# Attention and the end of layer 0 cut into nine panels beside the row gathers, and layer 0's sums with the destinations as weights

## The chip, the cores and the metric

One Trainium2 chip, one core. The metric is device microseconds (us) of one execution of the whole program. The engines are named as in the profile: PE (TensorE matmul), PEld (its weight loads), DVE (VectorE), ACT (ScalarE), POOL (GpSimd) and SP (SyncE, which here only starts transfers). A group (g) is 9 tiles of 128 edges; a unit (u) is two blocks of 9 destination nodes each, and two units stand beside each group. A chunk is 128 nodes.

## The reference

Four graph layers over one graph with 3125 nodes of 64 features and 103125 edges, sorted by destination. After each layer stands the sum with its input and a layer norm.

```python
x = _layernorm(x + _L0_gnn_ref(...))   # relu((x + sum_e relu(x[src] + edge_attr)) @ W.T + b)
x = _layernorm(x + _L1_gnn_ref(...))   # attention over each node's edges, out projection, layer norm
x = _layernorm(x + _L2_gnn_ref(...))   # two weighted passes over the edges
x = _layernorm(x + _L3_gnn_ref(...))   # neighbour means, three branches, softmax over them
```

The part that the change touches is layer 1's attention:

```python
qk = x @ qk_w.T + qk_b
v = x @ v_w.T + v_b
scores = jnp.clip(jnp.sum(qk[dst] * qk[src], axis=-1) / 8, -5.0, 5.0)
e = jnp.exp(scores - seg_max[dst]);  attn = e / segment_sum(e, dst)[dst]
out = segment_sum(attn[:, None] * v[src], dst)
```

## The kernel before, in words

Setup (to 66 us) loads edges and weights, turns them, and sets a flag on the data. With the flag at its usual value the kernel works densely; `with when(eng, GENERAL)` marks a general way that is skipped here, of which each engine runs only the load of the flag and a branch.

**The build** (66 to 1090 us, `setup_and_build`) does two things side by side.

- It makes two matrices from the edges: `adj` (in `arena`, uint8), how often source node p of chunk c stands at destination d, and the weighted one, written to DRAM for layer 2. Per unit: DVE's `make` compares (L1155, L1160) and multiplies (L1164) into one-hot tiles `hot_p` and `hot_key`; ACT's `times_lo` scales six of them (L1053); PE multiplies, 6 matmuls for the counts (L1098) and 12 for the weights (L1109), each 225 columns; ACT's `take` copies the upper halves of the weights (L1046) and then the counts (L1047); DVE's `lower` subtracts to get the lower halves (L1171).
- It sums layer 0's messages. Per group: POOL issues 9 indirect transfers, one per tile, that gather 128 rows of x into `rows_b` (L229, 4 buffers, so group g + 4 waits for the addition of group g); DVE's `add_rows` adds them to the edge attributes (L1184) and `destinations` makes the one-hot of the destinations (L1176); ACT's `relu` makes the messages (L1060, L1061); PE's `sums` multiplies 9 tiles with the messages as weights (66 columns) and the 16 columns of destinations moving (L1120); DVE's `add_sums` adds three windows of 66 x 16 into `agg` (L1192), at places that it reads into registers once for four groups (L1195).

The order is written out by hand, per engine, in loops of 8 groups (`Fori`). Each engine works in its own order and waits on semaphores:

```python
# ACT per group               # DVE per group
times_lo(2 * g + 2)           make(2 * g + 2);  lower(2 * g)
take(g, 0);  relu(g)          add_rows;  destinations
times_lo(2 * g + 3)           make(2 * g + 3);  lower(2 * g + 1)
take(g, 1)                    add_sums
```

**The end of layer 0** (1095 to 1147 us, L1568 to L1660) is one block over all nodes: 25 float32 products with `w_l0` (L1572), the degrees (L1576), the layer norm (`layer_norm`, L1517 to L1529, whose operations take 128 x 1600 elements), then x turned (L1584), queries (L1588) in two float16 halves `qk_hh` and `qk_ll` (L1612, L1614, L1653) and values `v_one` (L1593, L1659).

**Attention** (`dense_attention`, 1157 to 1367 us) takes every pair of a source chunk and 512 destinations, 25 x 6 tiles of 512 columns and 25 of 128. Per tile: two score matmuls (L1301), the clip on DVE (L1361), exp on ACT (L1336), the multiplication by `adj` on DVE (L1367), and the sum over sources on PE (L1309, float32, recorded as two matmuls). ACT copies each finished block into `agg` (L1343). The block after it starts with the output projection (L1747). Layers 2 and 3 follow, and the change leaves them alone but for small operations that move into the block of L1747.

Between two blocks all engines wait for each other. Functions that end a block and hold only the general way (`ring_memsets`, `edge_pass`, `clear_pass_sems`, `attention_pass`) still cost that wait and the flag.

## Time and profile before

| | us |
|---|---|
| median of 3 runs | 1832.5 (1830.34 to 1849.16) |
| the profiled execution | 1856.55 |
| its span, first to last instruction | 1854.8 |
| build, first to last gather issue | 66 to 1084.6 |
| end of layer 0 | 1095 to 1147 |
| attention | 1157 to 1367 |
| from layer 1's projection to the end | 1368.6 to 1854.8 |

A page of the profile gives busy time by engine, the span in 40 slices (one digit each, tenths busy), and groups of instructions by line. "Idle before" is the time the engine stood still just before these instructions, with what ended it. PEclk is the granted TensorE clock, where 1.00 is 2.4 GHz and 0.5 is 1.2 GHz.

### The profile page before, as it was taken

Reading aid. Unit: us, or ns where it says so; the run is one execution under the profiler, and the core shown is the slowest. Engines: PE = TensorE matmul, PEld = TensorE weight load, DVE = VectorE, ACT = ScalarE, POOL = GpSimd, SP = SyncE. Lnnn points to the kernel's source line nnn. Section 1 sums busy time; section 2 is a strip of 40 time slices with the busy share of each in tenths; the row PEclk is TensorE's granted clock in tenths of the full one; section 3 lists DMA queues with packets and bytes.
Section 4 is the critical chain, followed back from the end, with each engine's and each line's share of the span. In section 5 each row is a group of like instructions: output and inputs, shape, how many; then the busy total and the mean of one; then the engine's idle time right before and its main releaser. Section 6 shows DMA issues by size and latency. Waiting matters only on the chain. (4 is left out here: it accounts for less than half of the span.)

```text
span 1854.8 us, 27187 instructions
## 1 busy us (share of the span) xinstructions
PE 1221.2 (66%) x7492; PEld 873.3 (47%) x7493; DVE 1020.6 (55%) x2033; ACT 763.5 (41%) x1972; POOL 854.6 (46%) x844
## 2 busy tenths in 40 slices
PE   3566666666566666566666645999973775876780
PEld 2455555555455555455555533333342554556340
DVE  5876555555555555555555524999974001005448
ACT  0566555555555555555555402445430000002560
POOL 6777777777777777777777740000000001000000
PEclk8788877777777777777777755899976886885895
DMA  4343433333333333333333300000024984850000
GB/s 84 79 109 99 104 88 86 91 87 92 91 92 91 92 91 92 91 92 91 92 91 90 90 25 2 1 1 0 1 80 161 393 339 193 349 239 0 1 0 17
DMA packets 158782, 181.20 MB, mean 98 GB/s; under 512 B 128755, under 2 KB 131170, under 8 KB 155810
## 3 DMA queue, kind: packets, MB, share of 16 engines
q1 hardware_dynamic: 129920, 151.05, 24.2%
q0 software_dynamic: 26464, 28.43, 7.1%
q14 instruction: 128, 1.05, 0.2%
q10 hardware_dynamic: 2242, 0.21, 0.1%
q8 instruction: 28, 0.46, 0.1%
HBM read 138.27 MB, written 41.35 MB: 97 GB/s over the span
## 5 line engine op out<-in xcount | busy, mean ns | idle before, releaser
L229 POOL DMA_INDIRECT rows_b<-in_x,src_idx x806 | 800.9, 994 | 254.4 <-issue 245.3
L1053 ACT ACTIVATE hot_p<-hot_p,w_lo 128x128 f16<-128x128 f16 x1056 | 327.6, 388 | 218.9 <-DVE hot_p L1155 217.8
L1120 PE MATMUL ps<-hot_dst,msg_b 128*66 128x16 f32 x1612 | 161.7, 249 | 372.5 <-ACT msg_b L1061 367.8
L1109 PE MATMUL ps<-hot_key,hot_p 128*128 128x225 f16 x2112 | 347.9, 337 | 0.0
L1120 PEld LDWEIGHTS ps<-hot_dst,msg_b 128*66 128x66 f32 x1612 | 152.8, 194 | 398.3 <-issue 383.4
L1109 PEld LDWEIGHTS ps<-hot_key,hot_p 128*128 128x128 f16 x2112 | 266.3, 126 | 54.4
L1432 PE MATMUL ps<-wm,nodes 128*128 128x288 f16 x1100 | 174.7, 328 | 102.4 <-PEq L644 53.0
L1098 PE MATMUL ps<-hot_key,hot_p 128*128 128x225 f16 x1056 | 202.6, 353 | 6.2 <-DVE hot_key L1160 6.2
L1160 DVE TENSOR_TENSOR hot_key<-iota_key,key_two 128x678 f16<-128x678 f16 x352 | 180.4, 512 | 46.0 <-DVE hot_key L1160 25.2
L1432 PEld LDWEIGHTS ps<-wm,nodes 128*128 128x128 f16 x1100 | 117.7, 108 | 159.1 <-DMA wm<-weight_matrix 54.4
L1738 POOL MEMSET agg<- 128x3328 f32 x3 | 8.6, 2871 | 374.1 <-PEq L1743 215.1
L1309 PE MATMUL ps<-sc,v_one 128*65 128x512 f32 (+1 forms) x350 | 164.5, 556 | 2.5 <-DVE sc L1367 2.5
L1060 ACT ACTIVATE msg_b<-attr_b 128x576 f32<-128x576 f32 x90 | 61.6, 684 | 252.7 <-DVE attr_b L1184 252.7
L1171 DVE TENSOR_TENSOR w_out<-ps,w_out 128x450 f16<-128x450 f32 x176 | 110.2, 626 | 92.0 <-ACT w_out L1046 90.7
L1184 DVE TENSOR_TENSOR attr_b<-attr_b,rows_b 128x576 f32<-128x576 f32 x90 | 68.2, 757 | 162.0 <-DMA rows_b<-in_x,src_idx 162.0
L1098 PEld LDWEIGHTS ps<-hot_key,hot_p 128*128 128x128 f16 x1056 | 134.1, 133 | 33.6 <-issue 6.5
L1336 ACT ACTIVATE sc<-sc 128x512 f32<-128x512 f32 (+1 forms) x175 | 102.2, 584 | 103.9 <-DVE sc L1361 102.2
L1155 DVE TENSOR_TENSOR hot_p<-iota_p,p_two 128x768 f16<-128x768 f16 x176 | 97.9, 556 | 70.1 <-issue 67.8
L1361 DVE TENSOR_SCALAR sc<-ps 128x512 f32<-128x512 f32 (+1 forms) x175 | 110.9, 633 | 14.1 <-PE ps L1301 13.9
L1367 DVE TENSOR_TENSOR sc<-sc,arena 128x512 f32<-128x512 f32 (+1 forms) x175 | 111.9, 640 | 0.0
L1164 DVE TENSOR_TENSOR hot_p<-hot_p,hi_two 128x768 f16<-128x768 f16 x176 | 98.3, 559 | 24.0 <-DVE hot_key L1160 4.9
L1418 ACT ACTIVATE agg<-ps 128x288 f32<-128x288 f32 x22 | 9.0, 410 | 231.6 <-PE ps L1432 231.6
(240 smaller groups left out, 1243.5 us busy)
## 6 DMA issues: line engine op xcount, KB each, us to landing
wm<-weight_matrix SPq DMA_DIRECT2D x22, 3600.0 KB, 12.2
weight_matrix<-w_out SPq DMA_DIRECT2D x88, 450.0 KB, 2.7
attr_b<-in_edge_attr SPq DMA_DIRECT2D x89, 288.0 KB
rows_b<-in_x,src_idx POOLq DMA_INDIRECT x806
x<-in_x SPq DMA_DIRECT2D x1, 768.0 KB
out<-x SPq DMA_DIRECT2D x2, 384.0 KB
arena<-in_src SPq DMA_DIRECT2D x1, 384.0 KB
arena<-in_dst SPq DMA_DIRECT2D x1, 384.0 KB
```

The source lines that it names most:

```text
L229: pool.indirect_dma_start(rows_b[:, g % RB, j, :], None, ins["x"], bass.IndirectOffsetOnAxis(ap=src_idx[:, t:t + 1], axis=0)).then_inc(gat ...
L1053: last = nc.scalar.activation(hot_p[:, s, 2, j, :], hot_p[:, s, 0, j, :], ACT.Copy, scale=w_lo[:, bass.ds(u * UT + j, 1)])
L1098: mm = pe.matmul(into, lhsT=hot_p[:, s, 0, i * BT + j, :], rhs=cols, start=(j == 0), stop=(j == BT - 1))
L1109: mm = pe.matmul(into, lhsT=hot_p[:, s, part, i * BT + j, :], rhs=cols, start=(j == 0 and part == 1), stop=(j == BT - 1 and part == 2))
L1120: mm = pe.matmul(ps_agg[:, j // SG, :], lhsT=msg_b[:, k % 2, j, :], rhs=hot_dst[:, k % 2, j, :], start=(j == 0), stop=(j % SG == SG - 1 or ...
L1160: dve.tensor_tensor(split(hot_key[:, s, i * BT:(i + 1) * BT, :]), over_tiles(iota_key, BT, KPAD), pairs(key_two, i * BT, BT, KPAD), ALU.is ...
L1171: dve.tensor_tensor(w_out[:, k % 2, h, 1, :, :], ps_weight[h], w_out[:, k % 2, h, 0, :, :], ALU.subtract).then_inc(lo_out, 1)
L1309: pe.matmul(ps_v[h][:, 0:w], lhsT=v_one[:, c, :], rhs=sc[:, c % SR, 0:w], start=(c == 0), stop=(c == CHUNKS - 1)).then_inc(sum_mm, 1)
L1336: nc.scalar.activation(sc[:, c % SR, 0:w], sc[:, c % SR, 0:w], ACT.Exp, scale=1.0 / 8.0).then_inc(exped, 1)
L1361: dve.tensor_scalar(sc[:, c % SR, 0:w], ps_s[c % SR][:, 0:w], 40.0, -40.0, ALU.min, ALU.max).then_inc(clipped, 1)
L1367: dve.tensor_tensor(sc[:, c % SR, 0:w], sc[:, c % SR, 0:w], adj[:, c, bass.ds(b * DB, w)], ALU.mult).then_inc(probs_in, 1)
L1432: mm = pe.matmul(ps_w[b % 2].rearrange("p (u n) -> p u n", n=UW), lhsT=nodes16[:, c, :], rhs=wm[:, k, :, h, c, :], start=(c == 0 and h == ...
```

## The change

1. The build's loops are written out unit by unit, with constants where registers stood. Buffers of `hot_p` and `hot_key` go from 4 to 3.
2. Sums of layer 0: the destinations (16 columns) are the weights and the messages (66 columns) move; the result is 16 x 66, which ACT copies (`take_sums`) and PE turns back (`turn_sums`), before the same three additions. The registers with the places are loaded for each group.
3. The nodes are cut into nine panels: four of 4 chunks, one of 3, two of 2, two of 1. As soon as the last group that can hold an edge of a panel has been added (groups 15, 30, 45, 59, 70, 77, 84, 88, 89), the panel's linear product, residual, layer norm, turn, queries and values run, one stage per unit, within the build.
4. Attention goes over pairs of panels. A panel's nodes as sources against all earlier destinations, and all sources so far against the panel's destinations, are cut into 161 steps of at most 512 columns in 42 runs. The clip is now a Relu on ACT (`clamp`: 5 - score / 8, not below 0), exp follows on ACT with a minus sign, and DVE's `pick` takes the larger of it and e^-5 and multiplies by `adj` in one operation. A run's sum is added to `agg` by DVE (`add_run`). Steps 0 to 35 stand beside units 36 to 115, one per unit. From unit 124 it is two per unit in units 124 to 129, 146 to 169 and 174 to 195, and one in the others (64 steps by unit 146, 120 by unit 176, the first without a `make` or a store).
5. ACT's `take` copies the counts first and the weights after it. One bank of PSUM holds counts, two weights, one sums, two are shared by scores and panel stages, two hold the runs.
6. `dense_attention` and the usual way of layer 0's end go away as stages; their blocks keep the general way. Degrees' roots and the two additions of a bias row (on POOL) move into the block of the output projection. SP clears 57 semaphores where it cleared 21, now in `ring_memsets`. Setup gains nine small operations on one partition that check the panels' groups, and two stores.

```diff
-HOT = 4
+HOT = 3
...
+STEP = 512
+SR = 4
+CLIP = 5.0
+PANELS = ((0, 4), (4, 8), (8, 12), (12, 16), (16, 19), (19, 21), (21, 23), (23, 24), (24, 25))
+LH_AT = (0, 512, 0, 512, 0, 512, 768, 384, 0)
...
+def group_of_last_edge(nodes):
+    if nodes >= NODES:
+        return NG - 1
+    share = nodes / NODES
+    most = EDGES * share + 7 * math.sqrt(EDGES * share * (1 - share)) + 64
+    return min(NG - 1, math.ceil(most / (GB * P)) - 1)
+DONE = [group_of_last_edge(c1 * P) for _, c1 in PANELS]
+AT = [2 * (g + 1) + 1 for g in DONE]
...
+def attention_steps():
...
+def steps_by_unit():
+    ready = [at + 3 for at in AT]
+    units, n = [], 0
+    while n < len(STEPS):
+        u = len(units)
+        now = sum(1 for s in STEPS[n:] if ready[s.panel] <= u)
+        ahead = [r - u for r in ready if r > u]
+        count = min(2, now, -(-now // ahead[0]) if ahead else 2)
+        units.append(range(n, n + count))
+        n += count
+    return units
...
+    def take(u):
+        g, h = u // 2, u % 2
+        act.wait_ge(counts_mm, u + 1)
+        nc.scalar.copy(adj[:, :, u * UW:(u + 1) * UW], ps_count).then_inc(counts_taken, 1)
+        if h == 0 and g >= 2:
+            act.wait_ge(stored[g % 2], 16 * (g // 2))
         act.wait_ge(weights_mm, u + 1)
...
+    def take_sums(g):
+        act.wait_ge(sums_mm, g + 1)
+        if g:
+            act.wait_ge(agg_mm, g)
+        nc.scalar.copy(by_dst[:, 0:subs_in(g), :], ps_sums[:, 0:subs_in(g), :]).then_inc(by_dst_in, 1)
+    def clamp(n):
+        s = STEPS[n]
+        act.wait_ge(scored, n + 1)
+        if n >= SR:
+            act.wait_ge(totaled, n - SR + 1)
+        nc.scalar.activation(sc[:, n % SR, 0:s.m * s.w], shared_bank("score", n)[:, 0:s.m * s.w], ACT.Relu,
+                             bias=five[:, 0:1], scale=-1.0 / 8.0).then_inc(clamped, 1)
...
+    def root(p):
+        c0, c1 = PANELS[p]
+        act.wait_ge(var_in, p + 1)
+        nc.scalar.activation(stat[:, 4, c0:c1], stat[:, 2, c0:c1], ACT.Sqrt).then_inc(root_in, 1)
...
+    for u in range(SLOTS):
+        g = u // 2
+        if u + 2 < UNITS:
+            times_lo(u + 2)
+        for n in begun(u):
+            clamp(n)
+        for n in begun(u):
+            exponential(n)
+        if u < UNITS:
+            take(u)
+        if u % 2 == 0 and g < NG:
+            relu(g)
+        if u % 2 == 1 and g < NG:
+            take_sums(g)
+        for p in panels_at(u, 0):
+            root(p)
+        for p in panels_at(u, 1):
+            take_turned(p)
+        for p in panels_at(u, 2):
+            upper_qk(p)
...
+    def sums(g):
+        n = tiles_in(g)
+        pe.wait_ge(msg_in, g + 1)
         pe.wait_ge(dst_in, g + 1)
-        pe.wait_ge(agg_in, SUBS * g + 1)
-        for j in range(tiles):
-            mm = pe.matmul(ps_agg[:, j // SG, :], lhsT=msg_b[:, k % 2, j, :],
-                           rhs=hot_dst[:, k % 2, j, :], start=(j == 0),
-                           stop=(j % SG == SG - 1 or j == tiles - 1), skip_group_check=True)
-        mm.then_inc(agg_mm, 1)
...
+        if g:
+            pe.wait_ge(agg_in, SUBS * g)
+        for j in range(n):
+            mm = pe.matmul(ps_sums[:, j // SG, :], lhsT=hot_dst[:, g % 2, j, :],
+                           rhs=msg_b[:, g % 2, j, :], start=(j == 0),
+                           stop=(j % SG == SG - 1 or j == n - 1), skip_group_check=True)
+        mm.then_inc(sums_mm, 1)
+    def turn_sums(g):
+        pe.wait_ge(by_dst_in, g + 1)
+        for n in range(subs_in(g)):
+            t = pe.transpose(ps_agg[:, n, :], by_dst[:, n, :], ident[0:WD, 0:WD])
+        t.then_inc(agg_mm, 1)
...
+    def score(n):
+        s = STEPS[n]
...
+        pe.wait_ge(qk_in, s.panel + 1)
+        wait_for_bank("score", n)
+        for i in range(s.m):
+            into = shared_bank("score", n)[:, i * s.w:(i + 1) * s.w]
+            c = s.c + i
+            pe.matmul(into, lhsT=qk_hl[:, c * P:(c + 1) * P], rhs=qk_hl[:, s.d:s.d + s.w],
+                      start=True, stop=False)
...
+        mm.then_inc(scored, 1)
+    def total(n):
+        s = STEPS[n]
+        pe.wait_ge(v_in, s.panel + 1)
+        pe.wait_ge(picked, n + 1)
...
+        for i in range(s.m):
+            mm = pe.matmul(sums_bank(s.run)[:, 0:s.w], lhsT=v_one[:, s.c + i, :],
+                           rhs=sc[:, n % SR, i * s.w:(i + 1) * s.w], start=(s.first and i == 0),
+                           stop=(s.last and i == s.m - 1))
+        mm.then_inc(totaled, 1)
+    for u in range(SLOTS):
+        g = u // 2
+        for p in panels_at(u, 3):
+            values(p)
+        if u < UNITS:
+            counts(u)
+        if u % 2 == 0 and 0 < g <= NG:
+            turn_sums(g - 1)
+        for n in begun(u):
+            score(n)
+        for p in panels_at(u, 0):
+            linear(p)
+        for p in panels_at(u, 2):
+            queries(p)
+        if u < UNITS:
+            weights(u)
+        if u % 2 == 1 and g < NG:
+            sums(g)
+        for p in panels_at(u, 1):
+            turn(p)
+        for n in begun(u - 1):
+            total(n)
...
+    def residual(p):
+        c0, c1 = PANELS[p]
+        k = c1 - c0
+        dve.wait_ge(lin_mm, p + 1)
+        lin = shared_bank("lin", p)[:, 0:k * (D + 2)].rearrange("p (c d) -> p c d", d=D + 2)
+        x_p, sq = x[:, c0:c1, :], square[:, 0:k, :]
...
+        link(dve.scalar_tensor_tensor(x_p, lin[:, :, 0:D], 0.0, x_p, ALU.max, ALU.add))
+        dve.tensor_copy(degs[:, c0:c1, :], lin[:, :, D:D + 2]).then_inc(lin_taken, 1)
+        link(dve.tensor_reduce(mean, x_p, AX_X, ALU.add))
+        link(dve.tensor_scalar(mean, mean, 1.0 / D, None, ALU.mult))
+        link(dve.tensor_tensor(x_p, x_p, mean.unsqueeze(2).broadcast_to([P, k, D]), ALU.subtract))
+        link(dve.tensor_tensor(sq, x_p, x_p, ALU.mult))
+        link(dve.tensor_reduce(var, sq, AX_X, ALU.add))
+        dve.tensor_scalar(var, var, 1.0 / D, LN_EPS, ALU.mult, ALU.add).then_inc(var_in, 1)
...
+    def pick(n):
+        s = STEPS[n]
+        dve.wait_ge(exped, n + 1)
+        dve.wait_ge(counts_taken, min(UNITS, -(-(s.d + s.w) // UW)))
+        probs = sc[:, n % SR, 0:s.m * s.w].rearrange("p (m w) -> p m w", w=s.w)
+        dve.scalar_tensor_tensor(probs, probs, math.exp(-CLIP), adj[:, s.c:s.c + s.m, s.d:s.d + s.w],
+                                 ALU.max, ALU.mult).then_inc(picked, 1)
+    def add_run(r):
+        run = RUNS[r]
+        dve.wait_ge(totaled, run.last + 1)
+        if r:
+            dve.wait_ge(added, r)
+        into, of = agg[0:D + 1, run.d:run.d + run.w], sums_bank(r)[:, 0:run.w]
+        if run.fresh:
+            dve.tensor_copy(into, of).then_inc(added, 1)
+        else:
+            dve.tensor_tensor(into, into, of, ALU.add).then_inc(added, 1)
+    make(0)
+    make(1)
+    for u in range(SLOTS):
+        g = u // 2
+        if u + 2 < UNITS:
+            make(u + 2)
+        for p in panels_at(u, 1):
+            normalize(p)
+        for n in begun(u - 2):
+            if STEPS[n].last:
+                add_run(STEPS[n].run)
+        for n in begun(u - 1):
+            pick(n)
+        for p in panels_at(u, 3):
+            take_values(p)
+        for p in panels_at(u, 0):
+            residual(p)
+        if u < UNITS:
+            lower(u)
+        if u % 2 == 0 and g < NG:
+            add_rows(g)
+            destinations(g)
+        if u % 2 == 0 and 0 < g <= NG:
+            add_sums(g - 1, bases_of(g - 1))
+        for p in panels_at(u, 2):
+            lower_qk(p)
...
-            def total(b, h, c, w):
-                if c == 0:
-                    pe.wait_ge(sum_in, b + 1)
-                pe.wait_ge(probs_in, b * CHUNKS + c + 1 + SR)
-                pe.matmul(ps_v[h][:, 0:w], lhsT=v_one[:, c, :], rhs=sc[:, c % SR, 0:w],
-                          start=(c == 0), stop=(c == CHUNKS - 1)).then_inc(sum_mm, 1)
...
-            def exponential(b, c, w):
-                act.wait_ge(clipped, b * CHUNKS + c + 1 + SR)
-                nc.scalar.activation(sc[:, c % SR, 0:w], sc[:, c % SR, 0:w], ACT.Exp,
-                                     scale=1.0 / 8.0).then_inc(exped, 1)
...
-            def clip(b, c, w):
-                s = b * CHUNKS + c
-                dve.wait_ge(s_done, s + 1)
-                dve.wait_ge(sum_mm, s + 1)
-                dve.tensor_scalar(sc[:, c % SR, 0:w], ps_s[c % SR][:, 0:w], 40.0, -40.0,
-                                  ALU.min, ALU.max).then_inc(clipped, 1)
-            def pick(b, c, w):
-                s = b * CHUNKS + c
-                dve.wait_ge(exped, s + 1)
-                dve.tensor_tensor(sc[:, c % SR, 0:w], sc[:, c % SR, 0:w],
-                                  adj[:, c, bass.ds(b * DB, w)], ALU.mult).then_inc(probs_in, 1)
...
         attention_pass(1, qkv_table)
         clear_pass_sems()
-        dense_attention()
         layer1.close()
```

PE's order in the build, around one group, before (`hot_key,hot_p` counts and weights, `hot_dst,msg_b` the sums):

```order
L1093 REGISTER_ALU
L1098 MATMUL ps<-hot_key,hot_p 128x25x9 x6
L1103 REGISTER_ALU
L1109 MATMUL ps<-hot_key,hot_p 128x25x9 x12
L1092 ISA
L1093 REGISTER_ALU
L1098 MATMUL ps<-hot_key,hot_p 128x25x9 x6
L1103 REGISTER_ALU
L1109 MATMUL ps<-hot_key,hot_p 128x25x9 x12
L1115 REGISTER_ALU
L1117 ISA
L1120 MATMUL ps<-hot_dst,msg_b 66x16 x9
```

and PE's order after, for the two units 148 and 149 with two steps each (`qk_hl` the scores, `sc,v_one` the totals of the unit before):

```order
L1313 MATMUL ps<-hot_key,hot_p 128x25x9 x6
L1346 MATMUL ps<-ident,by_dst 66x16 x3
L1390 MATMUL ps<-qk_hl 128x512
L1397 MATMUL ps<-qk_hl,qk_lh 128x512
L1390 MATMUL ps<-qk_hl 128x512
L1397 MATMUL ps<-qk_hl,qk_lh 128x512
L1327 MATMUL ps<-hot_key,hot_p 128x25x9 x12
L1408 MATMUL ps<-sc,v_one 65x512 x2
L1313 MATMUL ps<-hot_key,hot_p 128x25x9 x6
```

The scores now stand between the counts and the weights of a unit, and the totals between the weights and the next counts; the sums went from 66 x 16 to 16 x 66 and are followed, a unit later, by three turns (L1346).

ACT's order before, one unit of a group (`hot_p` is `times_lo`, `w_out` and `arena` are `take`):

```order
L1053 ISA
L1053 ACTIVATE hot_p<-hot_p,w_lo 128x128
L1044 ISA
L1045 REGISTER_ALU
L1046 CAST w_out<-ps 128x450
L1047 ISA
L1047 COPY arena<-ps 128x25x18
L1058 REGISTER_ALU
L1060 ACTIVATE msg_b<-attr_b 128x9x64
```

and after, in unit 157, in which panel 5 begins, and the unit behind it (`stat` is the root of its layer norm):

```order
L1232 ACTIVATE sc<-ps,five 128x384 x2
L1238 ACTIVATE sc<-sc,five 128x384 x2
L1197 CAST arena<-ps 128x25x18
L1201 CAST w_out<-ps 128x450
L1224 COPY by_dst<-ps 16x198
L1244 ACT_TABLE_LOAD
L1244 ACTIVATE stat<-stat 128x2
L1207 ACTIVATE hot_p<-hot_p,w_lo 128x128 x6
L1232 ACTIVATE sc<-ps,five 128x384 x2
L1238 ACT_TABLE_LOAD
L1238 ACTIVATE sc<-sc,five 128x384 x2
```

Four operations of two steps stand ahead of the copies of the unit, the copies have changed places, and each root brings a table load for itself and one for the next exp.

DVE's order after, the two units ahead of that one:

```order
L1460 TENSOR_TENSOR hot_p<-iota_p,p_two 128x768
L1465 TENSOR_TENSOR hot_key<-iota_key,key_two 128x678 x2
L1469 TENSOR_TENSOR hot_p<-hot_p,hi_two 128x768
L1552 SCALAR_TENSOR_TENSOR sc<-sc,arena 128x384 x2
L1476 TENSOR_TENSOR w_out<-ps,w_out 128x450
L1488 TENSOR_TENSOR attr_b<-attr_b,rows_b 128x576
L1480 TENSOR_TENSOR hot_dst<-iota,dst_s 128x144
L1501 TENSOR_LOAD sub_dst
L1497 ISA
L1497 TENSOR_TENSOR agg<-agg,ps 66x16
```

The picks stand between `make` and `lower`; the load of the registers and the three additions into `agg` now follow the addition of the rows in the even unit.

## Rows read from the trace of the kernel before

**Rows 1.** The page: busy time, and the span in 40 slices of 46.4 us.

```profile
PE 1221.2 (66%) x7492; PEld 873.3 (47%) x7493; DVE 1020.6 (55%) x2033; ACT 763.5 (41%) x1972; POOL 854.6 (46%) x844
...
POOL 6777777777777777777777740000000001000000
```

**Rows 2.** Windows: start:end, length, busy PE, PEld, DVE, ACT, POOL, clock, DMA, GB/s.

```profile
66.00:775.00 709.00, 455.16 (x3384) 379.38 (x3384) 432.20 (x949) 392.69 (x1139) 542.00 (x549) 0.78 0.36 93
775.00:1087.00 312.00, 191.40 (x1386) 159.90 (x1386) 170.67 (x379) 155.21 (x449) 237.69 (x237) 0.76 0.34 88
...
1157.00:1369.00 212.00, 208.70 (x704) 80.37 (x702) 206.34 (x350) 106.54 (x184) 6.04 (x2) 0.97 0.00 1
```

**Rows 3.** Lines, 66 to 1090 us: busy us, mean ns, idle before.

```profile
L229 POOL DMA_INDIRECT rows_b<-in_x,src_idx x785 | 780.2, 994 | 239.2 <-issue 239.2
...
L1184 DVE TENSOR_TENSOR attr_b<-attr_b,rows_b 128x576 f32<-128x576 f32 x89 | 67.7, 760 | 156.0 <-DMA rows_b<-in_x,src_idx 156.0
```

**Rows 4.** Timeline of ACT, one early group: start, us, instructions.

```profile
93.22 0.51 ACT L1046 CAST w_out<-ps 128x450 f16<-128x450 f32 x1
...
98.11 0.52 ACT L1047 CAST arena<-ps 128x450 f32 x1
100.33 1.86 ACT L1053 ACTIVATE hot_p<-hot_p,w_lo 128x128 f16<-128x128 f16 x6 [1.69 <-DVE hot_p L1155]
102.09 0.51 ACT L1046 CAST w_out<-ps 128x450 f16<-128x450 f32 x1
```

**Rows 5.** Lines, 66 to 1087 us: DVE's first compare of a unit.

```profile
L1155 DVE TENSOR_TENSOR hot_p<-iota_p,p_two 128x768 f16<-128x768 f16 x176 | 97.9, 556 | 70.1 <-issue 67.8 <-DVE arena L1137 0.3
```

**Rows 6.** Timelines: gathers beside an addition of rows, and group 88's addition.

```profile
575.47 0.76 DVE L1184 TENSOR_TENSOR attr_b<-attr_b,rows_b 128x576 f32<-128x576 f32 x1 [1.84 <-DMA rows_b<-in_x,src_idx]
575.55 1.49 POOL L229 DMA_INDIRECT rows_b<-in_x,src_idx  x1 [0.30 <-issue]
...
577.35 1.01 POOL L229 DMA_INDIRECT rows_b<-in_x,src_idx  x1 [0.30 <-issue]
...
1079.28 0.76 DVE L1184 TENSOR_TENSOR attr_b<-attr_b,rows_b 128x576 f32<-128x576 f32 x1 [7.46 <-DMA rows_b<-in_x,src_idx]
```

**Rows 7.** Timeline, all engines, end of layer 0.

```profile
1135.91 0.62 ACT L1614 COPY qk_hl<-qk_hh 64x512 f16<-64x512 f16 x1
...
1136.44 0.25 ACT L1612 CAST qk_hh<-ps 128x128 f16<-128x128 f32 x1
...
1146.66 0.23 DVE L1659 COPY v_one<-ps 128x64 f32<-128x64 f32 x1
1156.55 1.28 ACT L1336 ACT_TABLE_LOAD   x1 [19.53 <-PEq L644]
```

**Rows 8.** Timeline, all engines, inside attention: one tile of 512 columns.

```profile
1199.83 1.02 PE L1309 MATMUL ps<-sc,v_one 128*65 128x512 f32 x2
...
1200.90 0.38 PE L1301 MATMUL ps<-qk_ll,qk_hl 128*128 x1
...
1201.12 1.02 PE L1309 MATMUL ps<-sc,v_one 128*65 128x512 f32 x2
```

**Rows 9.** Timeline of PE: two units of a group, and scores at the lower clock.

```profile
97.14 1.41 PE L1098 MATMUL ps<-hot_key,hot_p 128*128 128x225 f16 x6
98.34 2.51 PE L1109 MATMUL ps<-hot_key,hot_p 128*128 128x225 f16 x12
...
101.36 1.52 PE L1109 MATMUL ps<-hot_key,hot_p 128*128 128x225 f16 x12
...
1157.56 0.63 PE L1301 MATMUL ps<-qk_hh,qk_hl 128*128 128x512 f16 x1
```

**Rows 10.** Timelines: last additions of layer 0, its first matmul, layer 1's projection.

```profile
1089.23 0.47 DVE L1192 TENSOR_TENSOR agg<-agg,ps 66x16 f32 x2 [1.56 <-PE ps L1120]
...
1094.85 0.45 PE L1572 MATMUL ps<-w_l,agg 67*128 67x64 f32 x1 [5.75 <-PEq L644]
...
1368.64 9.46 PE L1747 MATMUL ps<-o_t,agg 65*128 65x65 f32 x50 [0.77 <-PEq L1293]
```

667 lines of the change are left out of this document (349 added, 318 removed).

## The prediction

> **What bounds the kernel now.** I read the page first, then windows by stage, the lines of the build, and timelines where one stage hands over to the next. Over the span POOL is busy for 46%, PE for 66%, so no engine bounds all of it; in the slices the reader should see two kernels in one [rows 1]: up to slice 23 POOL stands at 7 tenths in every slice, and behind it POOL does nothing. The lines of the build say what that 7 means: 785 gathers of 994 ns, each with 0.30 us of idle before it that has no releaser but "issue" [rows 3]. POOL never waits for data; one gather takes (780.2 + 239.2) / 785 = 1.299 us and a group of nine 11.69 us. DVE in turn waits 156.0 us for gathered rows at L1184 [rows 3]. So the build is bound by POOL, and there PE, DVE and ACT are busy for 455, 432 and 393 of 709 us [rows 2]. Then come 70 us of layer 0's end, and attention, where PE is busy for 208.7 and DVE for 206.3 of 212 us at a clock of 0.97 [rows 2]. One tile of 512 columns takes 1.29 us there, from total to total [rows 8].
>
> From the last additions of layer 0 to the first matmul of layer 1's projection lie 1368.6 - 1089.7 = 278.9 us [rows 10]. The change puts nearly all of this work beside the gathers. At most that much can be won, and nothing behind 1368.6 changes by more than about 1 us: the roots and reciprocals of the degrees. The two bias additions on POOL start with that block and have the 9.46 us of the projection as cover [rows 10]; what would stick out behind it is a few us at most.
>
> **How fast the build can go without its gathers.** What counts is a group's pace where the rows are there already. Early in the trace three groups are buffered: ACT's copy L1046 of a unit starts at 93.22 and again two units later at 102.09 [rows 4], 8.87 us a group. No engine is full then; it is a ring. ACT copies the weights' upper half, DVE subtracts, compares for the unit after next, ACT scales six tiles (1.86), then copies again. ACT waits 1.69 us for the compare [rows 4].
>
> Into this ring the change puts three things. (a) The counts are now copied ahead of the weights. They stood in ACT's gap behind L1046; now 0.41 us per unit (the copies' spacing, as from 102.09 the second one would start before the first's 0.51 is over) lies in the ring, 0.82 a group. (b) Register loads for each group instead of for every fourth: idle before the compare is 67.8 us over 22 loads [rows 5], 3.1 us each and now 0.8 per group. A load of 3 values instead of 12 could cost 0.8 or still 3.1; I take a quarter, as the values are a quarter. Against it stand the register operations that vanish from all engines' orders; I set both at 0.1 net. So the ring is at 8.87 + 0.82 + 0.1 = 9.8 us a group without steps. (c) Each step puts a Relu and an exp on ACT. Of two 512-column operations back to back the second starts 0.53 us after the first (1135.91 to 1136.44) [rows 7], so 1.06 us a step. The bounds are 0.5 (if half of it fits into ACT's 1.69 gap) and 1.3 (both at their full length of 0.62 each, with waits).
>
> A group with one step per unit then takes 9.8 + 2.1 = 11.9 us, against 11.7 of the gathers: free. With two per unit it takes 14.0 us, and the build leaves POOL's pace for ACT's. DVE has about 12 us of work in such a group and PE 11.4 at full clock (two units of 2.3 [rows 9], sums 1.3, four steps of 1.29), so both are near but not first.
>
> The sums of layer 0 I cost at nothing: nine loads and matmuls a group either way, and ACT's copy and three small turns lie in PE's and ACT's gaps. It could be half a microsecond a group either way.
>
> **The sum, on the profiled execution.** Unit 176 begins with group 88's addition, at 1079.3 [rows 6]; unit 124 stands 26 groups earlier, at 1079.3 - 26 x 11.69 = 775.
> - Delay until there: 36 picks and three panels, nine more setup operations. A gather that starts inside the row addition takes 1.49 us where its neighbours take 0.94 to 1.01 [rows 6]. If a third of the picks meet a gather so, 36 x 0.5 / 3 = 6, with setup and a panel's stalls 12: unit 124 starts at 787. (Bounds 0 and 30.)
> - Units 124 to 175: 26 x 9.8 + 84 steps x 1.06 = 344.
> - Panels 3 to 6 in that stretch: a table load for the root and one for the next exp, 1.28 each [rows 7], and ACT behind DVE's chain of eight small operations, some 0.3 each (one of 64 elements takes 0.23 [rows 7]): 5 each, 20. 787 + 344 + 20 = 1151, where the last rows landed at about 1090. POOL stops for want of buffers on the way (four are 35 us ahead), which costs nothing more.
> - Units 176 to 196: 41 steps at the 1.29 of attention [rows 8], 53; two last groups' additions 3, panels 7 and 8 10, the last two units' drain 5: 71. Attention ends at 1222.
> - Blocks: the two stretches without work ahead of 1094.85 and 1156.55 are 5.1 and 9.7 us [rows 7, 10]. They stay, one after the other, and layer 0's block joins them with 1: 16. No view shows a semaphore clear; 57 of them I take at 3 (0 to 17, at one flag load each). Projection starts at 1241.
>
> 1368.6 - 1241 = 127 us saved: a span of 1728 instead of 1854.8. The profiled execution (1856.55) is 24 us over the median of the runs shown, and I carry the saving over as it is: 1832.5 - 127 = **1706 us**. So 152 of 279 us come back: 61 as ACT's lag at the end of the gathers, 71 as the tail, 19 as bare blocks.
>
> [...] The trace has a gather of 1.49 us just behind the start of a row addition [rows 6]. [...] A pick has two SBUF inputs. [...]
>
> **Rivals.**
> - *Everything hides (low end), 0.22.* The steps' ACT work fits in the 1.69 us gap and unrolled code shortens the ring. Then the last group's addition comes at about 1091, as now plus little, and the tail of 41 steps and panels is all: 1091 + 60 + 19 = 1170, 198 saved, 1634. For it: ACT is busy for 155 of 312 us there [rows 2]. Against it: that gap is DVE's latency behind ACT's own copy, and a step can't stand in it, as the order puts steps behind `times_lo`.
> - *Picks block the gathers, 0.10.* Each of the 64 picks ahead of unit 146 adds 0.5 us to a gather, 32 in all where 12 were counted; behind it ACT rules and the gathers have slack. 20 us less saved: 1726. [...] Against it: only one gather in nine is long now.
> - *PE at 1.2 GHz (the other side), 0.06.* PE stands at 0.78 in the build [rows 2] and drops after each wait. If the new waits between scores and totals hold it at 0.5, the two units of a group take 3.7 each (1.20 from start to start and 2.51), sums 2.2, a step 0.86 + 1.71 = 2.57 (scores at 0.43 instead of 0.21, totals doubled) [rows 8, 9]: 26 x 9.6 + 84 x 2.57 = 466 and a tail of 41 x 2.57 + 18 = 123. 787 + 466 + 20 + 123 + 19 = 1415: 46 later than now, 1879. These terms are inverse to the clock, so it breaks even near a granted share of 0.54 from unit 124 on. Against it: attention, with the same matmuls, ran at 0.97.
> - *A partial form of this or a longer ring, 0.14.* Steps at 1.3, three-value loads at 1.5 us, clears at 10: 84 x 0.24 + 26 x 0.7 + 7 + 10 in the tail = 55 less saved: 1761.
> - *The change doesn't do what it says, 0.01.* The check of the panels' groups sends everything the general way; then it is slower by far. The margins in `group_of_last_edge` speak against it.
>
> **How the numbers follow.** The forecast with its own spread (1675 to 1740) has 0.47. A measurement of this kernel tells about 1% from no change, 18 us. The range reaches from the hidden end to somewhat past the partial form: 1635 to 1775; what lies below it and above it is about 0.2 together. Faster by over 1%: all but the slower rival, the general way and a small part of the partial form: 0.89; within 1%: 0.04; slower: 0.07.
>
> **What would show it.** Right: gathers of 1.30 us until about 900 us, then POOL idle with a wait on DVE's row additions; ACT nearly full in units 146 to 169, with 14 us a group and two copies and four step operations in each unit; the last L1184 at about 1150; 70 us from there to the last pick; a clock near 0.9 in between; projection at 1241. Wrong step by step: groups in that stretch at 11.7 (steps are hidden, first rival) or over 16 (the ring is longer, or PE is last, to be seen in what ACT waits for ahead of the weights' copy); gathers over 1.35 us in units 96 to 145 (picks block); a tail of more than 90 us (a latency loop of scores, clamp, exp, pick and totals over four buffers, not PE's 1.29).

## The result, and the profile after

The changed kernel takes 1724.6 us (median of 4 runs, 1720.3 to 1739.1) against 1840.8 for the kernel before (4 runs). The recorded ratio is 0.9347, 95% interval 0.9295 to 0.9398; the two medians by themselves give 0.937. The forecast was 1706, the range 1635 to 1775. The profiled execution took 1722.09, its span 1720.3.

The page after, with the slices that answer to [rows 1]:

```profile
PE 1161.4 (68%) x7928; PEld 785.3 (46%) x7929; DVE 948.9 (55%) x1980; ACT 895.9 (52%) x2232; POOL 881.3 (51%) x841
...
POOL 6777777777777777777777775710020000010000
```

And its windows, with the columns of [rows 2]: the gathers' stretch, the stretch in which two steps stand in many units, the tail, and all from layer 1's projection on.

```profile
66.00:805.00 739.00, 513.46 (x3795) 366.14 (x3796) 476.57 (x1039) 474.78 (x1298) 569.84 (x556) 0.86 0.35 90
805.00:1159.00 354.00, 273.02 (x1874) 171.97 (x1871) 238.28 (x518) 268.86 (x659) 242.33 (x230) 0.96 0.30 77
1159.00:1230.00 71.00, 60.62 (x415) 35.93 (x413) 43.51 (x99) 56.41 (x98) 0.00 (x0) 0.98 0.02 4
1250.00:1720.00 470.00, 287.09 (x1743) 191.37 (x1742) 144.43 (x210) 83.90 (x160) 23.93 (x8) 0.78 0.42 174
```

POOL's sevens are as before; behind them the dead stretch of layer 0's end and attention has shrunk from 279 us to the tail. Between 805 and 1159 no engine is full (PE is busy for 273 of the 354 us and ACT for 269): whatever sets the pace there is a chain through several engines. The lines of the build say which. Here they are over 66 to 1170 us:

```profile
L322 POOL DMA_INDIRECT rows_b<-in_x,src_idx x785 | 813.0, 1036 | 253.1 <-issue 236.8 <-DVE attr_b L1488 16.3
L1207 ACT ACTIVATE hot_p<-hot_p,w_lo 128x128 f16<-128x128 f16 x1056 | 327.5, 388 | 139.6 <-DVE hot_p L1460 139.4
...
L1476 DVE TENSOR_TENSOR w_out<-ps,w_out 128x450 f16<-128x450 f32 x176 | 110.2, 626 | 278.2 <-ACT w_out L1201 278.2
...
L1488 DVE TENSOR_TENSOR attr_b<-attr_b,rows_b 128x576 f32<-128x576 f32 x90 | 67.5, 750 | 37.6 <-DMA rows_b<-in_x,src_idx 37.5
```

ACT waits 139 us for DVE's first compare and DVE waits 278 us for ACT's copy of the weights: each waits for the other. DVE's wait for gathered rows has gone from 156.0 [rows 3] to 37.5. A gather takes 1.036 us instead of 0.994. In one unit with two steps the ring can be read off, ACT first, then DVE:

```profile
1091.40 1.86 ACT L1207 ACTIVATE hot_p<-hot_p,w_lo 128x128 f16<-128x128 f16 x6 [0.96 <-DVE hot_p L1460]
1093.17 1.13 ACT L1232 ACTIVATE sc<-ps,five 128x384 f32<-128x384 f32 x2
1094.20 1.22 ACT L1238 ACTIVATE sc<-sc,five 128x384 f32<-128x384 f32 x2
1095.32 0.55 ACT L1197 CAST arena<-ps 128x450 uint8<-128x450 f32 x1
1095.76 0.53 ACT L1201 CAST w_out<-ps 128x450 f16<-128x450 f32 x1
```

```profile
1093.69 1.15 DVE L1552 SCALAR_TENSOR_TENSOR sc<-sc,arena 128x512 f32<-128x512 f32 x2
1096.32 0.62 DVE L1476 TENSOR_TENSOR w_out<-ps,w_out 128x450 f16<-128x450 f32 x1 [1.48 <-ACT w_out L1201]
1096.87 0.75 DVE L1488 TENSOR_TENSOR attr_b<-attr_b,rows_b 128x576 f32<-128x576 f32 x1
1097.53 0.30 DVE L1480 TENSOR_TENSOR hot_dst<-iota,dst_s 128x144 f32<-128x144 f32 x1
1097.75 0.76 DVE L1497 TENSOR_TENSOR agg<-agg,ps 66x16 f32 x3
1098.43 0.55 DVE L1460 TENSOR_TENSOR hot_p<-iota_p,p_two 128x768 f16<-128x768 f16 x1
1099.01 1.06 DVE L1465 TENSOR_TENSOR hot_key<-iota_key,key_two 128x678 f16<-128x678 f16 x2
```

ACT's scalings (L1207) wait for a compare (L1460), the compare stands on DVE behind the subtraction (L1476), and the subtraction waits for the copy (L1201), which on ACT stands behind scalings, step operations and the counts' copy. DVE's picks (L1552) are not in this ring; the row addition and what follows it (1.6 us a group) are.

The panel that starts in unit 157, on ACT: the two table loads of 1.28 us.

```profile
1027.69 1.28 ACT L1244 ACT_TABLE_LOAD   x1
1028.99 0.21 ACT L1244 ACTIVATE stat<-stat 128x2 f32<-128x2 f32 x1
...
1031.89 1.28 ACT L1238 ACT_TABLE_LOAD   x1
```

The end: group 88's row addition (it answers to 1079.28 in [rows 6]), group 89's, the last sum added, and the projection (1368.64 in [rows 10]).

```profile
1158.85 0.75 DVE L1488 TENSOR_TENSOR attr_b<-attr_b,rows_b 128x576 f32<-128x576 f32 x1
...
1166.05 0.48 DVE L1488 TENSOR_TENSOR attr_b<-attr_b,rows_b 128x320 f32<-128x320 f32 x1
...
1229.80 0.22 DVE L1562 COPY agg<-ps 65x64 f32<-65x64 f32 x1 [1.64 <-PE ps L1408]
...
1248.21 2.15 PE L1945 MATMUL ps<-o_t,agg 65*128 65x65 f32 x9 [18.44 <-PEq L753]
```

So the projection starts 120.4 us earlier. The stretch behind it took 472.1 us here and 486.2 before; in the twelve profiles below it took 472 to 487 with the same code, so those 14 us are not the change's. The profiled execution of the changed kernel is one of the short ones: its span is 134.5 us below the one before, and only the 120.4 us ahead of the projection are counted for the change.

### The profile page after: what moved, and what is told of

Same layout as the page of the kernel before. It is cut to its first block and busy times, and to the rows that moved or that the text cites. A ratio compares the mean times of both kernels' runs of the same rounds, so it can differ in the third digit from the quotient of the medians.

```text
span 1720.3 us, 24303 instructions
## 1 busy us (share of the span) xinstructions
PE 1161.4 (68%) x7928; PEld 785.3 (46%) x7929; DVE 948.9 (55%) x1980; ACT 895.9 (52%) x2232; POOL 881.3 (51%) x841
## 3 DMA queue, kind: packets, MB, share of 16 engines
q8 instruction: 69, 1.13, 0.3%
## 5 line engine op out<-in xcount | busy, mean ns | idle before, releaser
L1207 ACT ACTIVATE hot_p<-hot_p,w_lo 128x128 f16<-128x128 f16 x1056 | 327.5, 388 | 139.6 <-DVE hot_p L1460 139.4
L1327 PE MATMUL ps<-hot_key,hot_p 128*128 128x225 f16 x2112 | 312.8, 313 | 0.0
L1327 PEld LDWEIGHTS ps<-hot_key,hot_p 128*128 128x128 f16 x2112 | 239.8, 115 | 58.2 <-issue 9.1
L1476 DVE TENSOR_TENSOR w_out<-ps,w_out 128x450 f16<-128x450 f32 x176 | 110.2, 626 | 278.2 <-ACT w_out L1201 278.2
L1313 PE MATMUL ps<-hot_key,hot_p 128*128 128x225 f16 x1056 | 167.5, 307 | 111.3 <-ACT arena L1197 104.1
L1408 PE MATMUL ps<-sc,v_one 128*65 128x512 f32 (+4 forms) x444 | 156.9, 478 | 95.8 <-DVE sc L1552 73.3
L1313 PEld LDWEIGHTS ps<-hot_key,hot_p 128*128 128x128 f16 x1056 | 107.1, 110 | 201.1 <-issue 180.9
L1338 PE MATMUL ps<-msg_b,hot_dst 128*16 128x66 f32 x1612 | 122.0, 236 | 55.8 <-DVE agg L1497 55.1
L1338 PEld LDWEIGHTS ps<-msg_b,hot_dst 128*16 128x16 f32 x1612 | 106.5, 104 | 80.9 <-ACT msg_b L1217 69.8
L1408 PEld LDWEIGHTS ps<-sc,v_one 128*65 128x65 f32 x444 | 49.3, 140 | 141.2 <-issue 134.1
L1232 ACT ACTIVATE sc<-ps,five 128x512 f32<-128x512 f32 (+2 forms) x161 | 100.7, 653 | 17.9 <-PE ps L1393 9.7
L1552 DVE SCALAR_TENSOR_TENSOR sc<-sc,arena 128x512 f32<-128x512 f32 (+2 forms) x161 | 102.4, 662 | 13.0 <-ACT sc L1238 10.8
L1201 ACT CAST w_out<-ps 128x450 f16<-128x450 f32 x176 | 93.5, 531 | 28.0 <-PE ps L1327 28.0
L1238 ACT ACTIVATE sc<-sc,five 128x512 f32<-128x512 f32 (+2 forms) x161 | 106.7, 695 | 1.8
L1460 DVE TENSOR_TENSOR hot_p<-iota_p,p_two 128x768 f16<-128x768 f16 x176 | 96.5, 549 | 0.3 <-issue 0.2
```

The lines of the kernel that those rows point to most:

```text
L1207: last = nc.scalar.activation(hot_p[:, u % HOT, 2, j, :], hot_p[:, u % HOT, 0, j, :], ACT.Copy, scale=w_lo[:, u * UT + j:u * UT + j + 1])
L1232: nc.scalar.activation(sc[:, n % SR, 0:s.m * s.w], shared_bank("score", n)[:, 0:s.m * s.w], ACT.Relu, bias=five[:, 0:1], scale=-1.0 / 8.0) ...
L1238: nc.scalar.activation(sc[:, n % SR, 0:s.m * s.w], sc[:, n % SR, 0:s.m * s.w], ACT.Exp, bias=five[:, 0:1], scale=-1.0).then_inc(exped, 1)
L1313: mm = pe.matmul(into, lhsT=hot_p[:, u % HOT, 0, i * BT + j, :], rhs=cols, start=(j == 0), stop=(j == BT - 1))
L1327: mm = pe.matmul(into, lhsT=hot_p[:, u % HOT, part, i * BT + j, :], rhs=cols, start=(j == 0 and part == 1), stop=(j == BT - 1 and part == 2))
L1338: mm = pe.matmul(ps_sums[:, j // SG, :], lhsT=hot_dst[:, g % 2, j, :], rhs=msg_b[:, g % 2, j, :], start=(j == 0), stop=(j % SG == SG - 1 o ...
```

## The experiments

Each is the changed kernel with one edit, unless it says otherwise. "g 62" and "g 88" are the starts of the row additions of groups 62 and 88 (units 124 and 176), 805.1 and 1158.8 in the changed kernel, 353.7 apart. In the twelve profiles below g 62 came between 785 and 801 us, so the stretch from g 62 to g 88 says more than either. The table has all of them; ratios are against the kernel before.

| | median us | ratio, 95% interval | g 62 | g 88 | g 62 to g 88 |
|---|---|---|---|---|---|
| changed kernel | 1724.6 | 0.9347 (0.9295 to 0.9398) | 805.1 | 1158.8 | 353.7 |
| e1 weights copied first | 1709.2 | 0.9263 (0.9213 to 0.9313) | 794.6 | 1132.4 | 337.8 |
| e2 sums direct | 1719.1 | 0.9343 (0.9302 to 0.9383) | 789.8 | 1142.9 | 353.1 |
| e3 runs behind picks | 1722.9 | 0.9348 (0.9292 to 0.9403) | 800.3 | 1155.4 | 355.1 |
| e4 steps behind the build | 1829.1 | 0.9929 (0.9900 to 0.9957) | 786.6 | 1086.9 | 300.3 |
| e5 no Relu | 1672.9 | 0.9084 (0.9028 to 0.9140) | 791.7 | 1102.6 | 310.9 |
| e6 half the clips on DVE | 1733.3 | 0.9409 (0.9352 to 0.9466) | 801.4 | 1164.9 | 363.5 |
| e7 no root | 1707.8 | 0.9278 (0.9216 to 0.9340) | 793.4 | 1140.5 | 347.1 |
| e8 rows behind the compares | 1694.1 | 0.9181 (0.9125 to 0.9236) | 785.1 | 1111.2 | 326.1 |
| e9 = e1 + e8 | 1701.1 | 0.9234 (0.9208 to 0.9259) | 793.1 | 1120.1 | 327.0 |
| e10 = e9 + subtraction moved | 1690.6 | 0.9152 (0.9117 to 0.9187) | 788.7 | 1111.2 | 322.5 |
| e11 pick with one input | 1719.2 | 0.9317 (0.9285 to 0.9350) | 797.9 | 1151.4 | 353.5 |
| e12 = e10 + one input | 1679.8 | 0.9103 (0.9056 to 0.9151) | 784.6 | 1097.1 | 312.5 |

**e1, the counts' place.**

```diff
     def take(u):
-        act.wait_ge(counts_mm, u + 1)
-        nc.scalar.copy(adj[...], ps_count).then_inc(counts_taken, 1)
         ...
         nc.scalar.copy(w_out[...], ps_weight[h]).then_inc(hi_out, 1)
+        act.wait_ge(counts_mm, u + 1)
+        nc.scalar.copy(adj[...], ps_count).then_inc(counts_taken, 1)
```

> ACT copies the weights' upper half first and the counts after it, as in the kernel before; all else as in the changed kernel. My theory: the counts' copy lies in the ring of ACT and DVE that sets the pace from unit 124 on, at 0.41 us per unit, so a group there takes 0.8 us less (9.4 to 8.6 without steps, 13.8 to 13.0 with four), 26 groups save about 20 us: the row addition of group 88 starts near 1140 instead of 1158.8, and the whole takes 1704. Rival: the counts have one bank, so PE's counts, and the scores that stand behind them on PE, come later by the length of the weights' copy, and what is won on ACT is lost there: the same group pace, 1724 or up to 10 us more, with idle time of PE ahead of the counts that ends on the counts' copy.

Groups of two steps went from 12.0 to 11.1, those of four from 13.2 to 14.4 down to 12.3 to 13.6: 0.9 a group, 0.82 had been predicted. From g 62 to g 88 that is 15.9 us and not 26 x 0.9 = 23, since the panels' groups hardly moved (18.0 and 19.3 us after 18.7 and 19.2 for panel 5, for instance); the median fell by 15, with intervals that just overlap. The theory holds outside the panels' groups. The rival, a wait for the counts' single bank, does not show in the others; in the panels' groups no run separates it.

**e2, layer 0's sums as before.** PE's `sums` writes `ps_agg` with `lhsT=msg_b`, `rhs=hot_dst`; `take_sums` and `turn_sums` are gone.

> Layer 0's sums again with the messages as weights and the destinations moving, into the bank that the additions read; no copy by ACT, no turn back. All else as in the changed kernel. My theory, as predicted: the turned form is worth nothing in either direction, since PE is not in the ring; PE's sums go from 122 back to about 160 us busy, ACT loses one small copy per group: within 3 us of 1724. Rival: PE's order puts the sums between the weights and the totals, and the longer sums (0.45 us a group) delay the totals and the next counts, at 26 ring-bound groups 12 us: 1736. Second rival: the copy of 0.3 us and the turn's latency cost more than PE's shorter sums save, and this is faster by 5 to 10 us.

The same ratio, and g 62 to g 88 the same within 0.6 us: worth nothing either way, as costed.

**e3, runs behind picks.** On DVE the loop over `add_run` and that over `pick` change places.

> DVE's addition of a finished run's sum stands behind the picks of its unit instead of ahead of them. All else as in the changed kernel. My theory: in the tail the loop is addition of the run (waits for PE's totals), pick, totals, 3.3 us for two steps; with the pick first the tail is left with ACT's four operations or PE's four passes, 2.6 us for two steps. Some 20 units in the tail: 14 us less there (71 to 57), nothing before it: 1710. Rival: the runs' two banks come free later, so the totals wait for them instead, and the tail stays at 71 (1724).

Missed. From group 89's addition to the last pick it took 63 us, against 62. PE's totals in the tail of e3 show the rival, they now wait for the bank:

```profile
1197.70 1.90 PE L1408 MATMUL ps<-sc,v_one 128*65 128x512 f32 x4 [1.14 <-DVE agg L1562]
...
1203.70 1.52 PE L1408 MATMUL ps<-sc,v_one 128*65 128x384 f32 x7 [0.57 <-DVE agg L1564]
```

The last two panels have one chunk each, so every step of 512 columns in them is a run of its own: there the addition belongs to the loop in whatever place.

The same run shows something that it was not made for. POOL's gathers between 805 and 1090 us, in the changed kernel (shown again under e10) 1.053 us each, are short in e3, although its picks still read two inputs:

```profile
L322 POOL DMA_INDIRECT rows_b<-in_x,src_idx x200 | 200.8, 1004 | 84.2 <-issue 58.8 <-DVE attr_b L1488 25.3
```

The longest gather takes 1.62 us there. In the changed kernel eight take over 1.7 and up to 2.08, six of them begun inside the addition of a run that two picks follow at once. It cost nothing there, as the ring sets the pace, but it bears on e11 and e12.

**e4, steps behind the build.** `ready = [186 for at in AT]` and `LH_AFTER = (-1,) * 9`.

> All 161 attention steps stand behind the build (two per unit from slot 186 on); the nine panels of layer 0's end stay inside it. Panels no longer wait for the scores that read the lower halves, so some lower halves are overwritten before they are read: the scores miss part of that small correction, at the same work. My theory: without steps the gathers bind the build to its end, at 1.30 us each; the row addition of group 88 starts at 1079 + 12 = 1091, the panels cost at most their 5 us each on slack, and the steps take 161 x 1.65 (the loop of the tail), about 255: 1091 + 15 + 255 + 18 + 472 = 1851. So nearly all that the changed kernel gains is attention beside the gathers. Rival: the ring is slowed by the unrolled code, panels and copies' order, not by the steps; then group 88 comes at 1110 or later also here. Second rival: without the build around it the tail runs at the 1.29 us of the kernel before, 208 in all: 1800.

The build is back at the gathers' pace: from g 62 to g 88 11.55 us a group, g 88 at 1086.9 (1091 expected, 1079.3 before). So it is the steps that slow the ring, not the unrolled code or the panels. The panels beside the gathers alone save 22 us in the profile (projection at 1346.6), 14 in the median; the rest is attention. From the first pick to the last the 161 steps took 216 us, 1.35 each: between my 1.65, which I had taken from the worst part of the tail, and the second rival's 1.29.

**e5, no Relu.** `clamp` is left out and `exponential` reads the bank: `activation(sc, bank, ACT.Exp, scale=1.0 / 8.0)`.

> ACT's Relu of each step is left out: exp reads the scores from PSUM itself, scaled by 1/8. This leaves out the upper end of the clip (the lower end stays in DVE's operation). All else as in the changed kernel. It measures what the Relu costs where ACT's ring sets the pace. My theory: 0.65 us for each of the 84 steps in units 124 to 175, 55 us, until the gathers bind again at their 12 us a group: groups of four steps come down from 13.8 to 12.0, the row addition of group 88 starts at 805 + 26 x 12 + 5 = 1122 instead of 1158.8; in the tail ACT is out of the way, but PE's 2.6 us for two steps stays: 5 us. In all 1724 - 42 = 1682. Rival: the steps' cost is latency through PE, ACT and DVE, so one of two ACT operations gone saves only a part: under 15 us, groups of four steps still over 13.

Groups of four steps came down to 11.0 to 12.2, of two to 10.3; from g 62 to g 88 43 us less, where the expectation comes to 37, and the total 52 less where I had 42. The tail gave only 1.4 us (69.8 from g 88 to the last sum, after 71.2) and not 5; in the profile the rest is g 62, 13.4 us earlier, by which executions differ anyway. A group of four steps typically lost 2.5 us, 0.63 a Relu, and one of two steps 1.7, 0.85 a Relu (where it stands alone, the exp also waits for its end): ACT's step operations cost their full length.

**e6, half the clips on DVE.**

```diff
+    def dve_clamp(n):            # odd n; on ACT the exp of these has no bias
+        dve.tensor_scalar(sc[...], shared_bank("score", n)[...], -1.0 / 8.0, -CLIP, ALU.mult, ALU.max
+                          ).then_inc(clamped_d, 1)
     for n in begun(u - 1):
         pick(n)
     for p in panels_at(u, 3):
         take_values(p)
+    for n in begun(u):
+        dve_clamp(n)
```

> Every second step's clip from above (scale by -1/8, not below -5, so the exp with a minus sign is the same) is done by DVE behind its picks instead of by ACT; all else as in the changed kernel. My theory of the ring: per unit it goes ACT's copy of the weights (0.5), DVE's subtraction (0.63), in even units row addition, destinations and sums (1.6), the first compare (0.55), ACT's six scalings (1.9), the steps' ACT operations, ACT's counts (0.4). A Relu taken from ACT gives 0.65 back, but ACT's second exp then waits for DVE, which has 1.6 of make, two picks of 0.65 and the clip ahead of it: 0.3 net per unit with two steps, nothing in the others. 33 such units: 10 us, 1714. Rival A: what counts is ACT's busy time, so 42 steps x 0.65 = 27 us are saved: 1697. Rival B: DVE's clip waits for PE's scores and holds its subtraction up: slower, 1735 or more.

My 10 us did not come, and neither did A's 27: groups of two steps 12.4 instead of 12.0, of four up to 15.3, from g 62 to g 88 9.8 us more. The medians' intervals overlap. ACT in one unit:

```profile
1090.97 0.72 ACT L1253 ACTIVATE sc<-sc,five 128x512 f32<-128x512 f32 x1
1092.58 0.52 ACT L1250 ACTIVATE sc<-sc 128x384 f32<-128x384 f32 x1 [0.89 <-DVE sc L1577]
```

The exp waits 0.89 us for DVE's clip (L1577), which stands behind compares, run addition and two picks. DVE's spare time lies elsewhere, in front of its subtraction. Rival B's mechanism was another one (DVE waiting for scores), though its sign was right.

**e7, no root.** `root(p)` is left out and the reciprocal is taken of the variance, so layer 0's norm is wrong by that root.

> The root in the panels' layer norm of layer 0 is left out (rows are multiplied by 1/variance instead of 1/its root), so ACT has no table load for the root nor the one for the next exp, nine times each; all else as in the changed kernel. My theory: the groups in which a panel starts take 17 to 19 us instead of 14 because of the two table loads of 1.28 each on ACT and about as much again of waits between PE, DVE and ACT: they come down by 2.6 to 3 us, in the five panels between units 124 and 181 about 15 us, before unit 124 nothing: 1710. Rival: the long groups are DVE's chain of eight small operations and PE's float32 products, and the table loads stand in ACT's waiting time: under 5 us.

From g 62 to g 88 6.6 us less, and from group 89 to the last pick 4.2: 11 in all (the median says 17, where g 62 came 12 us earlier too). The two groups in which panel 4 runs fell together by 2.0 us, panel 5's by 1.9 and panel 6's by 2.9. So the two table loads, 1.28 us each, cost 2 to 3 us a panel; the rest of the panels' cost (up to 8 us, below) was not taken apart further.

**e8, rows behind the compares.** DVE's `add_rows`, `destinations` and `add_sums` stand right behind `make(u + 2)`.

> DVE's row addition, destinations and additions into agg (1.6 us a group) stand behind the compares and the multiplication of the even unit instead of behind its subtraction; all else as in the changed kernel. My theory: they lie in the ring only because they stand between the subtraction and the next compare, for which ACT's scalings wait. Behind the compares they lie beside ACT's scalings: ring-bound groups get 1.6 us shorter, down to the 12 us of the gathers. About 15 groups of four steps from 13.8 to 12.2 and the panels' groups alike: g 62 to g 88 takes 328 us instead of 354, in all 1698. Rival: the additions into agg wait for PE's turned sums of the group before, and the picks and the subtraction behind them come later by as much: same group pace, 1724, or slower where the gathers bind, since a late row now holds up the subtraction too.

326.1 instead of the expected 328; the median 30.5 us less. The ring's reading holds, and the rival falls. And the floor is reached here already: between 805 and 1090 us POOL waits for no buffer (its idle is 63.4 us, all "issue", over 208 gathers of 1.072 us), so nine gathers take 9 x (1.072 + 0.305) = 12.4 us, and a group took 326.1 / 26 = 12.5.

**e9 and e10, both orders, and the subtraction behind the first compare.** In e10 `make` waits for `weights_mm` ahead of its first compare and then does `lower(u - HOT)`.

> Both orders at once: ACT copies the weights ahead of the counts, and DVE's row addition, destinations and additions into agg stand behind the compares. My theory: the two gains are parts of the same ring, 0.9 and 1.6 us a group, and add up until the gathers' 12 us a group bind again: groups of four steps, 13.8 in the changed kernel and 12.4 with the rows behind, come to 11.5 and so to the gathers' pace; group 88 at 1095 to 1100 (1111 with the rows alone), 10 to 15 us less than with the rows alone: about 1682. Rival: with the counts late, PE's counts and scores wait, and now that DVE is out of the ring PE is in it: the same 1694 as with the rows alone.

> As the kernel with both orders, and DVE's subtraction of the lower halves of the weights stands behind the first compare of the unit three later, which now waits for PE's weights instead of for ACT's copy. My theory: the copy and the subtraction (0.5 and 0.63 per unit, 2.3 a group) leave the ring, so no group but those of the panels is over the gathers' pace: group 88 near 1090, 5 to 10 us less than with both orders, 1675; the tail and the blocks stay. Rival: PE, with 11.4 us of work in a group of four steps, binds there, or the multiplication of the make comes later and PE's weights wait for it: no further gain, 1682 or slower.

e9 missed: no gain over e8 (1701 and 1694 are within their intervals), though ring-bound groups alone had given 0.9. e10 brought 10 us over e9 and nothing certain over e8. It is the fastest complete version, 2.1% faster than the changed kernel by the ratios. What holds both back is what e8 had met, and shows in POOL's line between 805 and 1090 us. In the changed kernel:

```profile
L322 POOL DMA_INDIRECT rows_b<-in_x,src_idx x202 | 212.8, 1053 | 72.4 <-issue 60.1 <-DVE attr_b L1488 12.3
```

and in e10:

```profile
L322 POOL DMA_INDIRECT rows_b<-in_x,src_idx x203 | 224.3, 1105 | 61.9 <-issue 61.9
```

In e10 POOL waits for no buffer: the gathers bind. But a gather takes 1.105 us there, so with 0.305 of issue a group is 12.7 us and not 11.7. Single ones are far longer; POOL and DVE in e10:

```profile
1041.34 0.94 POOL L322 DMA_INDIRECT rows_b<-in_x,src_idx  x1 [0.30 <-issue]
1042.42 0.68 DVE L1568 TENSOR_TENSOR agg<-agg,ps 65x512 f32<-65x512 f32 x1
1042.59 3.00 POOL L322 DMA_INDIRECT rows_b<-in_x,src_idx  x1 [0.30 <-issue]
1043.02 1.28 DVE L1556 SCALAR_TENSOR_TENSOR sc<-sc,arena 128x512 f32<-128x512 f32 x2
...
1044.23 0.55 DVE L1462 TENSOR_TENSOR hot_p<-iota_p,p_two 128x768 f16<-128x768 f16 x1
1044.69 0.62 DVE L1480 TENSOR_TENSOR w_out<-ps,w_out 128x450 f16<-128x450 f32 x1
```

**e11 and e12, picks with one input.** `tensor_scalar(probs, probs, e^-5, 1.0, max, mult)` in place of the pick, so the counts don't weigh the sums; e11 in the changed kernel, e12 in e10.

> DVE's pick no longer multiplies by the counts: it reads one tile instead of two, so attention's sums are over all pairs; all else as in the changed kernel. My theory: the second input is what delays gathers beside it. In the profile of the changed kernel 81 gathers that start beside a pick take 1.175 us on average, others 0.945 alone: they come down to 0.95. Up to unit 124 that is 36 picks and some 8 us, so the row addition of group 62 starts near 795 instead of 805; from there on the ring binds, and the pick does not stand in it: groups of 12.0 and 13.8 as before; in all within 8 us of 1724. Rival: any DVE operation on 512 float32 columns beside a gather delays it, or the delays come from elsewhere: gathers beside a pick stay at 1.15 to 1.2. Second rival: the pick is in the ring: groups shorter by 0.5 us or more, 1710 or less.

> The kernel with both orders and the moved subtraction, and DVE's pick without the multiplication by the counts (one input instead of two, 0.43 us instead of 0.66), so attention's sums are over all pairs. It asks why that kernel gained less than its ring gave back. My theory: with the ring shortened the gathers bind again, and they have become slower beside the picks: between 805 and 1090 us POOL has no idle but its issue there, and a gather takes 1.105 us on average (1.053 in the changed kernel), single ones 2.7 to 3.0 beside an addition of a run and two picks in a row. Without the second input these fall to 1.0 to 1.04, some 12 us over 200 gathers: group 88 at 1099 instead of 1111, in all 1678. Rival: these long gathers come from DVE being busy without a gap, one input or two; they stay at 1.09 or more, and group 88 comes at 1107 or later.

In e11 the ring's pace is as it was (12.0, 13.2 to 14.4), so the pick is not in the ring. In e12 gathers fell from 1.105 to 1.060 and g 88 came at 1097.1 (1099 expected, 1111.2 in e10), the median 11 us less, with intervals that overlap. So the picks' delay of the gathers is a part of what held e10: over the 0.993 us of e4's gathers in that stretch, 0.045 of the 0.112 went and 0.067 stayed.

That it was the second input is not shown. The edit also makes the pick shorter (0.43 us for 0.66). And e3 has shorter gathers with both inputs kept: gathers beside a pick (those that overlap it longer than any other DVE operation) take 1.18 us in the changed kernel (84 of them), 1.13 to 1.19 in e1, e2 and e7, 1.055 in e11 (36), and 1.02 in e3 (81). So where the picks stand between DVE's other operations seems to count at least as much as what they read. e3's order inside e10, which would ask this where the gathers bind, was not run. The 8 us by which g 62 was to come earlier in e11 say nothing either: it came 7 earlier, but in e2, with the picks as they were, 15.

## Why the prediction was right

By its own steps, on the profiled execution:

| | predicted | measured |
|---|---|---|
| unit 124 (g 62) starts | 787 | 805.1 (785 to 801 in the twelve others) |
| units 124 to 175 with panels | 344 + 20 = 364 | 353.7 |
| unit 176 (g 88) starts | 1151 | 1158.8 |
| tail to the last sum | 71 | 71.0 |
| blocks ahead of the projection | 19 | 18.4 |
| projection | 1241 | 1248.2 |

- *The build leaves POOL's pace for ACT's where two steps stand in a unit.* Right: groups of four steps take 13.2 to 14.4 us (14.0 predicted), of two 12.0 (11.9). e4 shows that the steps do it, e5 that their ACT operations do. Two of the signs named did not come: ACT is busy for 133 of 176 us in units 146 to 169, not nearly full, as the ring also holds its waits for compares; and POOL waits for row additions for 16 us in all, as its own gathers had become longer.
- *The ring, 9.8 without steps.* It is about 9.4 (groups with neither steps nor a wait for rows: 9.4 to 9.9). The counts' copy is in it with 0.9 instead of 0.82 (e1). The register loads, 0.8 a group in my sum, are not to be seen: the additions into `agg` follow the destinations without a gap. That term, right for one load over four groups, was wrong for the new place.
- *A step 1.06 us on ACT.* Mis-sized: (12.0 - 9.4) / 2 = 1.3 where one stands in a unit, as the exp waits for the end of its Relu (862.08 to 863.40 from Relu to copy), about 1.15 where two can interleave. The 0.53 behind it was read between a copy of 512 columns and a cast of 128 [rows 7], not between two operations of 512 columns as the prediction has it.
- *Panels, 5 us each.* They measure 5 (panel 4), 10 (panel 5) and 3 (panel 6) by what their groups take over the others with as many steps; 2 to 3 of each are table loads (e7). Panel 3 begins in unit 121 and belongs to the delay before unit 124, not here.
- *Units 124 to 175, 364 against 353.7.* Errors offset each other: over 25 groups the ring took 10 us less than in the sum, 80 steps about 9 more, the panels 2 less. And group 87 took 7.2 us instead of 14, because behind unit 173 no compares are left and there is no ring: 7 less, a term that the sum didn't have.
- *Delay until unit 124, 12 us.* Too small: 30 in the profiled execution, 10 to 26 in the others. 8.5 of the 30 are panel 3 (its two groups take 31.9 us for the 23.4 of the gathers' pace). Most of the rest are the gathers themselves: up to unit 124 they take 1.027 us each instead of 0.989, and 560 x 0.038 = 21. The premise "one gather in nine is long" was wrong twice: before the change it was one in fifteen, and in the changed kernel it is one in four, most of them beside compares (below). e4, with no step there, has a delay of 11.6, so the compares and panels alone use up my 12. What the picks add is not settled: group 60's addition starts at 759.0 us in e4, at 773.2 here, and between 756 and 770 in the eleven others. (The 36 steps ahead of unit 124 stand in 36 of the units 36 to 115, not in all of them.)
- *Tail, 41 steps of 1.29 with 18 for the rest.* The sum is exact, its parts not: the 40 steps behind step 120 take 55.7 us in e4 with nothing else about, 1.39 each, and 66.9 here, so the leftovers of the build cost 11.
- *Blocks.* 18.4 against 19: the waits between blocks stay. SP's records have the 57 clears from 1230.51 to 1233.70, 3.2 us where I had 3; the largest single piece is one branch of PE over skipped code, 3.8 us from 1243.02.
- *Sums with the destinations as weights, at nothing.* Right (e2).
- *The rivals.* The granted clock was 0.96 from unit 124 on, so PE at 1.2 GHz is out. Its premise that PE "drops after each wait" was too strong: in the kernel before, waits of 3.54 and 2.00 us ended at 96.00 and 104.87 us; PE was at 1.2 GHz from 97.1, and at 2.4 GHz from 100.5 to 114.1, over the end of the second. (Also, PE's work in a group of four steps adds up to 4.6 + 1.3 + 5.2 = 11.1 and not to 11.4.) "Everything hides" fell in the ring. "Picks block the gathers": gathers beside a pick do take 1.18 us instead of 0.945, half of the 0.5 us that the rival had for each, and in e10 this is a part of the bound.

So the mechanism and the stretch that it rules were right, and that the projection fell within 7 us owes something to luck: a start 18 us late met a stretch 10 us short. The span came within 8 us (1728 and 1720.3) with another piece of luck, since the unchanged stretch behind the projection took 14 us less than before. The median came out at 1724.6 where 1706 was forecast: I carried the saving over to a median of 1832.5, which with a fourth run is 1840.8, and the saving is 116 us between medians against 120 in the profiles.

## What to carry to other kernels

When no engine is full, look for two engines that each show a large wait for the other: add up only what stands between the two waits, on both. Work in that ring costs its full length (e5), and moving it from one engine to the other gained nothing (e6), while the same work placed beside the ring is free: from g 62 to g 88, another place for 1.6 us a group of DVE's work won 27.6 us (e8), where leaving out the panels' table loads won 6.6 (e7). And when the ring is short enough, check the floor beneath it again, for the work that now overlaps may have raised it: nine gathers took 11.7 us before and 12.4 in e8, so that little was left there for e9 and e10.

## What the runs showed of the hardware

Gathers beside dense DVE work are slow in a way that the single long gather of before had not shown. Of those that start between 66 and 1090 us, 53 of 784 took over 1.1 us before, 42 of them beside the row addition and 6 beside nothing but a unit's compares and multiplication. After, it is 181 of 756, and 99 of them beside these alone; in e4, where no picks stand there, 127 of 782. POOL and DVE in the changed kernel:

```profile
501.08 0.94 POOL L322 DMA_INDIRECT rows_b<-in_x,src_idx  x1 [0.31 <-issue]
501.13 1.06 DVE L1465 TENSOR_TENSOR hot_key<-iota_key,key_two 128x678 f16<-128x678 f16 x2
502.23 0.56 DVE L1469 TENSOR_TENSOR hot_p<-hot_p,hi_two 128x768 f16<-128x768 f16 x1
502.33 1.28 POOL L322 DMA_INDIRECT rows_b<-in_x,src_idx  x1 [0.30 <-issue]
502.82 0.69 DVE L1552 SCALAR_TENSOR_TENSOR sc<-sc,arena 128x512 f32<-128x512 f32 x1
```

and DVE before, where the loop's register operations left a gap between the compares:

```profile
506.88 0.51 DVE L1160 TENSOR_TENSOR hot_key<-iota_key,key_two 128x678 f16<-128x678 f16 x1
507.55 0.51 DVE L1160 TENSOR_TENSOR hot_key<-iota_key,key_two 128x678 f16<-128x678 f16 x1 [0.15 <-DVE hot_key L1160]
```

The reading that fits is that a gather gets through in the gaps between DVE operations from SBUF, and that unrolled code has no gaps. It was not tried by itself (a kernel with gaps put back would), so it stays a reading. It does not by itself explain why e3's gathers are shorter, with the same operations in another order.

The Trainium skill ("SBUF — State Buffer", who interferes with whom) says that a DVE instruction with two SBUF inputs contends with a GpSimd instruction that reads SBUF. A gather takes its row numbers from `src_idx`, which lies in SBUF, and the trace agrees for the row addition: before the change 55 gathers that started inside it took 1.34 us, and 273 that started beside no DVE operation 0.94. It is no full account, as 322 that started inside a unit's f16 compares or multiplication, which have two SBUF inputs too, took 0.995. The same section of the Trainium skill says that `tensor_scalar` can enter a mode that contends with GpSimd as well. e11's and e12's pick is a `tensor_scalar` and took 0.43 us for 0.66, so by the Trainium skill these two runs need not have ended the contention. No run here shows which mode the operation was in.
